# Attention cores with a maximum: all products of probabilities and values of a step between its two score pairs, all row blocks behind the second pair

### What does this kernel compute?

```python
# a0
w = jnp.einsum('bhqd,bhkd->bhqk', q, k) / dk
w = jax.nn.softmax(w * mask - (1.0 - mask) * NEG_BIG, axis=-1)
a = jnp.einsum('bhqk,bhkd->bhqd', w, v)
...
# a1: clip(-100, 100), minus the row's maximum, exp, 1e-6 and 1e-8 added around two divisions, causal
attn = _custom_softmax(attn)
out = jnp.einsum('bhqk,bhkd->bhqd', attn, v)
...
# b1
scores = jnp.einsum('bhqd,bhkd->bhqk', q, k) / math.sqrt(D_HEAD)
probs = jax.nn.softmax(scores, axis=-1)
out = jnp.einsum('bhqk,bhkd->bhqd', probs, v)
```

### Which lines change?

The weights of the three parts of a step, by which the row blocks are spread and the two marks are found, go from (2, 2, 4) to (0, 4, 0). All products of a step are issued in part 0, behind the first score pair; part 2 holds nothing but an event that is listed there. The two constants of the marks stay.

```diff
@@ -136,7 +136,7 @@
 def beside_of(steps, rows):
 
 
-    parts = [(s, part, (BW - q0) * cost) for s, (_, _, q0, _) in enumerate(steps) for part, cost in enumerate((2, 2, 4))]
+    parts = [(s, part, (BW - q0) * cost) for s, (_, _, q0, _) in enumerate(steps) for part, cost in enumerate((0, 4, 0))]
     beside = [[[] for _ in range(3)] for _ in steps]
     left = [sum(w for _, _, w in parts[k + 1:]) for k in range(len(parts))]
     split_at = max(k for k in range(len(parts)) if left[k] >= SPLIT_AHEAD)
@@ -872,10 +872,9 @@
                                 at, free = rows_of_head(j, QK_ROWS + MAX_ROWS)
                                 pe.matmul(slot[:, q0:BW], A["K"][q][at, free, kt * P:(kt + 1) * P],
                                           A["Q"][q][at, free, qb * BW + q0:(qb + 1) * BW], start=True, stop=True).then_inc(st_full, 1)
-                            if part == 0 and len(values[s]) > 1:
-                                value_at(u, values[s][0], general)
-                        elif values[s]:
-                            value_at(u, values[s][-1], general)
+                            if part == 0:
+                                for t in values[s]:
+                                    value_at(u, t, general)
                         for kind, b in beside(u, s, part):
                             if kind == "rows":
                                 rows_of(*b)
```

### What did one profiled run look like?

One profiled execution on the slowest core, in us unless ns is written; L12 is line 12 of the kernel. 1 busy time (PEld: TensorE's weight loads), 2 busy tenths in 40 slices (PEclk: granted clock), 3 DMA queues, 4 the chain that ended last, 5 costly groups with the idle time before them and its releaser, 6 DMA issues. The chain is left out here.

```text
span 4635.9 us, 69153 instructions
## 1 busy us (share of the span) xinstructions
PE 3642.8 (79%) x22426; PEld 1831.1 (39%) x22426; DVE 2788.8 (60%) x4379; ACT 2783.4 (60%) x5286; POOL 1623.2 (35%) x1702
## 2 busy tenths in 40 slices
PE   3888867965998597688884289994788888639998
PEld 2233335741223474233332267772122222226776
DVE  5766745444665645566664754446888888374444
ACT  2566644755886375266663068872577777507777
POOL 0122215742221475212120268881000000027887
PEclk8899977987999699799997589997799999859999
DMA  3101000014322000101000100002000000000000
GB/s 94 28 23 29 23 20 1 0 36 91 61 46 37 19 0 24 56 22 29 22 22 1 41 1 1 0 5 78 15 22 15 22 15 15 22 21 1 0 0 19
DMA packets 81822, 113.42 MB, mean 24 GB/s; under 512 B 25830, under 2 KB 59532, under 8 KB 80244
## 3 DMA queue, kind: packets, MB, share of 16 engines
q1 hardware_dynamic: 81144, 109.67, 8.9%
q0 software_dynamic: 384, 0.08, 0.0%
HBM read 79.26 MB, written 29.94 MB: 24 GB/s over the span
## 5 line engine op out<-in xcount | busy, mean ns | idle before, releaser
L1815 POOL TENSOR_TENSOR f_low<-f_hs,f_high 128x512 fp32r<-128x512 f32 x832 | 1073.3, 1291 | 404.6 <-ACT f_high L1766 366.4
L1801 DVE TENSOR_TENSOR f_hs<-f_h,f_psS 128x512 f32<-128x512 f32 x832 | 572.3, 688 | 720.7 <-ACT f_h L1772 719.7
L974 DVE TENSOR_REDUCE a_halfmax<-a_row 128x2 f32<-128x1024 f32 (+3 forms) x768 | 705.8, 956 | 319.8 <-PE a_row L813 161.3
L935 ACT ACTIVATE a_prob<-a_st 128x512 f32<-128x512 f32 (+3 forms) x1536 | 645.4, 496 | 269.1 <-PE a_st L873 268.1
L1772 ACT ACTIVATE f_h<-f_psH,f_b 128x512 f32<-128x512 f32 x832 | 573.6, 689 | 275.2 <-PE f_psH L80 267.6
L974 DVE TENSOR_REDUCE b_halfmax<-b_row 128x2 f32<-128x1024 f32 x512 | 601.6, 1221 | 135.7 <-PE b_row L803 135.7
L935 ACT ACTIVATE b_prob<-b_st 128x512 f32<-128x512 f32 x1024 | 533.0, 605 | 138.0 <-PE b_st L873 137.0
L1766 ACT ACTIVATE f_high<-f_hs 128x512 fp32r<-128x512 f32 x832 | 517.9, 622 | 0.9 <-DVE f_hs L1801 0.9
L873 PE MATMUL a_st<-a_Q,a_K 51*128 51x512 bf16 (+3 forms) x1536 | 360.8, 341 | 122.6 <-ACT a_prob L935 113.4
L78 PE MATMUL f_psY<-f_high,f_W2h 128*128 128x512 f32 x832 | 404.0, 486 | 2.6 <-POOL f_low L1815 2.6
L773 POOL TENSOR_SCALAR_AFFINE_SELECT a_prob<-a_prob 128x512 f32<-128x512 f32 x256 | 162.5, 635 | 623.8 <-ACT a_prob L935 623.8
(11 more groups left out here) (349 smaller groups left out, 4971.1 us busy)
## 6 DMA issues: line engine op xcount, KB each, us to landing
a_Q<-scratch_q SPq DMA_DIRECT2D x384, 32.0 KB
f_stage<-in_f_W SPq DMA_DIRECT2D x4, 2304.0 KB, 9.0
b_Q<-scratch_ql SPq DMA_DIRECT2D x108, 64.0 KB
b_K<-scratch_kl SPq DMA_DIRECT2D x108, 64.0 KB
scratch_q<-a_piecesq SPq DMA_DIRECT2D x48, 128.0 KB
scratch_k<-a_piecesk SPq DMA_DIRECT2D x48, 128.0 KB
a_K<-scratch_k SPq DMA_DIRECT2D x64, 96.0 KB
b_Q<-scratch_q SPq DMA_DIRECT2D x192, 32.0 KB
```

The costliest lines, as they stand in the source:

```text
L935: nc.scalar.activation(prob[:, s % RING_P, j, q0:BW], st[n % ST][:, q0:BW], ACT.Exp, scale=scale).then_inc(st_read, 1)
L974: nc.vector.tensor_reduce(halfmax[:, v % 2, pr::HG // 2, qt, half], row[n % RS][:, :, 0:width], AX_X, ALU.max).then_inc(row_read, 1)
L1801: nc.vector.tensor_tensor(hs[:, k % RA, :], h[:, k % RA, :], psG[(NE * p + e) % 2][:, :], ALU.mult).then_inc(hs_ready, 1)
L1815: nc.gpsimd.tensor_tensor(low[:, k % RH, :], hs[:, k % RA, :], high[:, k % RH, :].bitcast(F32), ALU.subtract).then_inc(low_ready, 1)
```

### How fast was the old version?

| | before |
|---|---|
| time, median of 3 runs | 4633.53 us (4628.66 to 4642.61) |
| the profiled execution: its time, its span | 4637.6 us, 4635.9 us |
| PE (TensorE) busy | 3642.8 us, 79% |
| DVE (VectorE) busy | 2788.8 us, 60% |
| ACT (ScalarE) busy | 2783.4 us, 60% |
| POOL (GpSimd) busy | 1623.2 us, 35% |
| exponentials, L935, stages a | 1536, 645.4 us, idle before them 269.1 us, 268.1 of it for score blocks |
| exponentials, L935, stage b | 1024, 533.0 us, idle before them 138.0 us, 137.0 of it for score blocks |
| reductions, L974, stages a | 768, 705.8 us, idle before them 319.8 us |
| reductions, L974, stage b | 512, 601.6 us, idle before them 135.7 us |

### What was expected?

It took VectorE to bound the last stage's steps (about 2.42 us) and PE to be fullest in the causal stages. Terms -42+14+7-22+18 = -25 us gave 4608 us, range 4565 to 4660.

### Faster or slower?

The edit cost 1.8% of the run time.

The changed kernel takes 4721.87 us (median of 4 runs, 4717.72 to 4730.23) against 4638.07 us for the kernel before beside it (4628.66 to 4646.45): ratio 1.0184, 95% interval 1.0156 to 1.0211. It is slower by 84 us, where 25 us less was forecast.

The account below looks back on a forecast made before the run.

Parts of the forecast that it names:

- The causal stages, the step that failed: Both causal stages, PE the fullest engine: longer starts (+18) against a more even order (-22), 4 us less.
- a more even order of scores, products and row blocks: Causal stages: the more even order may return 0.8 us in each of 28 units, -22 us.
- The strongest way to slower: Causal stages: gathered narrow row blocks block PE on two row slots, ScalarE starves 1.5 us more per unit; 4660 us.
- The last stage, right in mechanism, too small in size: Last stage's loop: PE's wait vanishes, VectorE sets about 2.42 us per plain step (-42); steps with two products cost +14.
- the steps with two products: Last stage: both products stand in one gap, VectorE starves about 0.5 us more, 28 times, +14 us.
- The starts, about right: Ahead of the loops: more row blocks reduced first, +7 us in the last stage, +18 in the two causal stages.

### Why was the prediction wrong?

It forecast 4608 us, 25 less, and 4721.87 us were measured.

**The main cause.** `beside_of` counts two marks of a unit by constants, and these were left alone while the total of the weights halved. So in the causal stages the split, the step from which the row blocks belong to the unit after the next, moved from step 6 to step 1. With the row blocks all behind the second score pair, this put PE's waits for the row blocks' PSUM slots where its granted clock falls, to 0.83 and 0.78 in the two causal loops from 0.94 and 0.92 before, and the same matmuls took longer. The causal loops grew by 56.0 and 61.5 us, and 39.7 and 47.3 us of that are the moved marks. Two runs show it. With the marks put back alone the kernel took 4616.09 us, 105.8 less (in the profiled executions 87.0 in the causal loops and 26.3 in the three starts), and the clock was 0.94 and 0.92 again. With the marks left moved and some row blocks' matmuls repeated, useless work where PE used to wait, it took 4630.06 us with a clock of 0.94 in both loops. Of the two marks it is not the turn of the maxima: with that one alone put back the kernel took 4746.10 us.

**The causal stages, the step that failed.** The prediction put them at 4 us less: two longer starts (+18) against a more even order of scores, products and row blocks, which "may return 0.8 us in each of 28 units (-22)". The two loops came out 117.5 us longer instead of 22 shorter. The term rested on busy shares, took every matmul at its duration of before, and priced the marks as a longer start only; where they put the row blocks in the loop was left out of the sum. Taken apart by runs: the products moved alone, with weights and marks of before, made the causal loops 9.8 and 15.2 us shorter, about the 22 forecast. Products moved and row blocks gathered behind the second pair, with the marks in place, made them 16.3 and 14.2 us longer at the clock of before. The moved marks added the 39.7 and 47.3 us. Moved by themselves in the kernel before they cost the loops only 4.8 and 7.5 us, so this price belongs to moved marks and gathered row blocks together.

**The strongest way to slower** named PE blocked on the row slots and ScalarE starved behind it, with 4660 us. The blocking is real: PE's waits for VectorE in the causal stages rose from 50.2 to 146.0 us. But they are as long with the marks put back (160.4 us), where the causal loops are only 30.5 us longer than before and the kernel is faster than before. The dear part, the lower clock, was not in it. And ScalarE starves not at the exponentials (266.3 us against 268.1 before) but ahead of the copies of the transposed output, behind the two products (208.9 against 87.8). With the marks put back these are 233.6 and 139.4 us, so 51.6 us of the rise of 121.1 at the copies stand at the clock of before, and 69.5 went with the marks.

**The last stage, right in mechanism, too small in size.** The prediction said that the product between the score pairs takes PE's wait away, and that VectorE then sets a step of about 2.42 us instead of 2.67 in about 12 steps of 14 units (-42), while the steps with two products cost 0.5 us each, 28 times (+14): -28 in all for the loop. A plain step takes 2.39 us, VectorE without a gap, and the loop lost 55.3 us. The term that was mis-sized most is the steps with two products: such a step and the one without a product ahead of it took 6.36 us before and 6.28 in the changed kernel, so nothing was lost there. With the products alone moved it was: the two steps of a unit with two products took 4.93 and 5.46 us on average against 4.31 and 4.42 before, and the loop grew by 14.3 us. The plain steps gave somewhat more than forecast, 0.28 us each. A unit went from 45.99 to 41.80 us (turn of the maxima to the next one's, mean of 12).

**The starts, about right.** Forecast +25 (7 + 18), measured +28.4. In the last stage the program puts 9 row blocks of unit 1 ahead of the loop before, where the prediction took 10, and 16 after.

The Trainium skill, "TensorE: Matmul & The Clock Gate", section "A second HAM failure mode: psum-queue depth-cycling", says that short and frequent idles of PE between groups of matmuls, as PSUM banks are cycled, can make its clock swing between two levels, beside the case of waits for a DMA. The traces here agree: the waits at one fall in a unit were 0.64 and 0.69 us and the one at the other 1.15 us, each for a PSUM slot, and the granted clock of the stretches is 1.00 and 0.50.

**What stays open.** Why one layout holds the clock and the other does not is not settled. The kernel with the marks back has two or three gathered blocks per step as well, and as much waiting. In the changed kernel a wait of 1.13 us left the clock full in the same unit in which one of 1.15 us stood at a fall. One of the two falls in a unit follows waits just ahead of the narrow diagonal steps, where PE has least to do; that this is what makes the layout harmful was only argued. The split was not put back by itself, and what the gathered row blocks cost with the marks in place (30.5 us) was not taken apart further.

### What carries over to other kernels?

A constant that is compared with a sum of weights has to move with the weights: here both constants left alone cost 106 us, and scaled with them the same change was 0.56% faster than the kernel before (95% interval 0.34 to 0.77%). Where PE is the fullest engine, read the granted clock of each stage beside its busy time: the same matmuls with a longer busy time, at waits as long, point to a clock loss, and then it matters where PE waits and not only how much: kernels with 50 and with 160 us of such waits had the same clock here, and one with 146 us a lower one. A change of two parts should be priced as a pair and singly: in the last stage the products alone cost 14 us and the row blocks alone 24 us, and both together saved 52.

### What did the runs show of the hardware?

Added work made the kernel faster: 1,356 more matmuls on PE, 678 in each causal loop, took 91.8 us off, since the granted clock of these loops rose from 0.83 and 0.78 to 0.94. Waits of 0.64, 0.69 and 1.15 us for a PSUM slot stood at the falls, no longer than others that left the clock alone, as one of 1.13 us in the same unit. The largest loss of the study, 435 us with the row blocks moved alone and the marks in place, went with a clock of 0.66 in both causal loops.
